# Norming the next image on GpSimd instead of VectorE

## What was changed

For images 1 to 15 the norm moves to GpSimd. Each half is done in three operations, with a wait between them: subtract the mean and multiply by the inverse deviation, multiply by the gain, add the shift into xpad. The first half stands behind the inverse sums of the fourth chunk (qc 3), the second behind those of the fifth (qc 4), ahead of the small operation token_rstd2. VectorE keeps the norm of image 0 alone.

```diff
--- before.py
+++ after.py
@@ -694,6 +694,21 @@
                         g.indirect_dma_start(routed[:, :], bass.IndirectOffsetOnAxis(ap=slot[:, a, col:col + 1], axis=0),
                                              xhat2[:, k, :], None).then_inc(sent, 16)
 
+            def image_normed(i, h):
+
+                rows = lambda a: a.rearrange("p (a b) -> p a b", b=SW)
+                if h == 0:
+                    pool.wait_ge(img_rstd, i + 1)
+                    for part in range(2):
+                        pool.wait_ge(scr_w[part], 16 * i)
+                    pool.wait_ge(xn_flat, 2 * i)
+                g.tensor_scalar(x_sb[:, h, :], x_sb[:, h, :], img[:, 0:1], img[:, 5:6], ALU.subtract, ALU.mult
+                                ).then_inc(xg_sb, 1)
+                pool.wait_ge(xg_sb, 2 + 4 * (i - 1) + 2 * h + 1)
+                g.tensor_tensor(x_sb[:, h, :], x_sb[:, h, :], lng[:, h, :], ALU.mult).then_inc(xg_sb, 1)
+                pool.wait_ge(xg_sb, 2 + 4 * (i - 1) + 2 * h + 2)
+                g.tensor_tensor(interior(h), rows(x_sb[:, h, :]), rows(lnb[:, h, :]), ALU.add).then_inc(xn_sb, 1)
+
             for i in range(B):
                 unpad_image(pool, i)
                 if i:
@@ -712,6 +727,8 @@
                     inverse_wide(i, qc)
                     if qc == 2 and i + 1 < B:
                         image_rstd(pool, i + 1)
+                    if qc in (3, 4) and i + 1 < B:
+                        image_normed(i + 1, qc - 3)
                     if qc == TPC:
                         token_rstd2(i, 0)
                 token_rstd2(i, 1)
@@ -796,22 +813,18 @@
                 dve.wait_ge(stat_ps, 2 * i + 2)
                 v.tensor_scalar(img[:, 4:5], bank(at_bank)[0:HALF, 1:2], 1e-5, None, ALU.add).then_inc(img_veps, 1)
 
-            def gain(i, h):
-                if i == 0 and h == 0:
+            rows = lambda a: a.rearrange("p (a b) -> p a b", b=SW)
+
+            def gain(h):
+                if h == 0:
                     dve.wait_ge(w_ld["ln"], 32)
                 v.scalar_tensor_tensor(out=x_sb[:, h, :], in0=x_sb[:, h, :], scalar=img[:, 0:1],
                                        in1=lng[:, h, :], op0=ALU.subtract, op1=ALU.mult).then_inc(xg_sb, 1)
 
-            def shift(i, h):
+            def shift(h):
                 if h == 0:
-                    dve.wait_ge(img_rstd, i + 1)
-                    dve.wait_ge(xg_sb, 2 * (i + 1))
-                    if i:
-
-                        dve.wait_ge(xn_flat, 2 * i)
-                        for h2 in range(2):
-                            dve.wait_ge(scr_w[h2], 16 * i)
-                rows = lambda a: a.rearrange("p (a b) -> p a b", b=SW)
+                    dve.wait_ge(img_rstd, 1)
+                    dve.wait_ge(xg_sb, 2)
                 v.scalar_tensor_tensor(out=interior(h), in0=rows(x_sb[:, h, :]), scalar=img[:, 5:6],
                                        in1=rows(lnb[:, h, :]), op0=ALU.mult, op1=ALU.add).then_inc(xn_sb, 1)
 
@@ -821,10 +834,10 @@
             deviation(0, 4)
             variance(0, 4)
             for h in range(2):
-                gain(0, h)
+                gain(h)
             dve.wait_ge(setup_pool, 4)
             for h in range(2):
-                shift(0, h)
+                shift(h)
             dve.wait_ge(setup_pool, 7)
             v.tensor_copy(ident_g[:, 0:HALF], ident[0:HALF, 0:HALF])
             v.tensor_tensor(block_mask[:, :], mask_wide[:, 0:2 * W], mask_wide[:, 2 * W:P], ALU.max)
@@ -1209,9 +1222,7 @@
                 image_steps = {6: lambda: stats(i + 1, 0), 8: lambda: stats(i + 1, 1), 10: lambda: stats(i + 1, 2),
                                12: lambda: (stats(i + 1, 3), partition_mean(i + 1)),
                                15: lambda: deviation(i + 1, pass_bank(passage(i).stat[0])),
-                               18: lambda: variance(i + 1, pass_bank(passage(i).stat[1])),
-                               20: lambda: gain(i + 1, 0), 22: lambda: gain(i + 1, 1),
-                               25: lambda: shift(i + 1, 0), 27: lambda: shift(i + 1, 1)}
+                               18: lambda: variance(i + 1, pass_bank(passage(i).stat[1]))}
                 splits = []
                 if i + 1 == B:
```

## What the kernel has to compute

```python
mu = jnp.mean(x, axis=(1, 2, 3), keepdims=True)
var = jnp.mean((x - mu) ** 2, axis=(1, 2, 3), keepdims=True)
xn = (x - mu) * jax.lax.rsqrt(var + EPS) * ln_g + ln_b
Q = _proj(xn, wq_p, bq_p, wq_d, bq_d)
K = _proj(xn, wk_p, bk_p, wk_d, bk_d)
V = _proj(xn, wv_p, bv_p, wv_d, bv_d)
...
return jnp.einsum('bcij,oc->boij', out, w_f) + b_f[None, :, None, None] + xn
```

## Where the time went without the edit

| | |
|---|---|
| median of three executions | 3578.33 us |
| the profiled execution | 3575.47 us |
| its span in the profile | 3573.7 us |
| TensorE busy | 3160.0 us (88%) |
| VectorE busy | 2340.1 us (65%) |
| ScalarE busy | 1836.0 us (51%) |
| GpSimd busy | 1088.3 us (30%) |
| mean granted clock of TensorE | 0.943 |

### One profiled run, no edit

One profiled execution on the slowest core, in us unless ns is written; L12 is line 12 of the kernel. 1 busy time (PEld: TensorE's weight loads), 2 busy tenths in 40 slices (PEclk: granted clock), 3 DMA queues, 4 the chain that ended last, 5 costly groups with the idle time before them and its releaser, 6 DMA issues. The chain is left out here.

```text
span 3573.7 us, 72996 instructions
## 1 busy us (share of the span) xinstructions
PE 3160.0 (88%) x26642; PEld 2424.0 (68%) x26642; DVE 2340.1 (65%) x5963; ACT 1836.0 (51%) x3868; POOL 1088.3 (30%) x1542
## 2 busy tenths in 40 slices
PE   4898898988989889898898988974999999999995
PEld 1666566665666656666566665653888888888885
DVE  3777677676766767667677676766455656565664
ACT  0546365463654636546365463643555555555553
POOL 2121202202022020220202202022356565565654
PEclk9999899999989999899999998987999999999998
DMA  7446434364443644436444364440234333333332
GB/s 182 112 107 166 109 106 125 103 163 110 110 120 105 164 107 109 121 104 157 116 109 122 108 161 107 105 138 27 60 93 124 107 120 111 110 107 118 113 114 87
DMA packets 231513, 414.46 MB, mean 116 GB/s; under 512 B 66775, under 2 KB 130199, under 8 KB 230089
## 3 DMA queue, kind: packets, MB, share of 16 engines
q1 hardware_dynamic: 202478, 357.62, 37.3%
q0 software_dynamic: 24576, 50.36, 4.6%
q10 hardware_dynamic: 4107, 1.81, 0.3%
HBM read 242.82 MB, written 117.71 MB: 101 GB/s over the span
## 5 line engine op out<-in xcount | busy, mean ns | idle before, releaser
L952 DVE TENSOR_REDUCE minus_max<-ps 128x1 f32<-128x128 f32 (+7 forms) x768 | 575.8, 750 | 307.1 <-PE ps L1685 300.6
L1384 ACT ACTIVATE p_sb<-ps,minus_max 128x128 f32<-128x128 f32 (+7 forms) x768 | 567.8, 741 | 166.8 <-DVE minus_max L952 164.2
L1695 PE MATMUL ps<-ident,p_sb 128*128 128x128 f32 x3456 | 551.7, 285 | 31.5 <-ACT p_sb L1384 9.2
L1683 PE MATMUL ps<-KS,QS 96*128 96x512 f32 (+3 forms) x1152 | 428.2, 429 | 125.2 <-DMA QS<-QKh 86.3
L1271 DVE TENSOR_TENSOR g_lo<-g,g_hi 128x512 fp32r<-128x512 f32 x402 | 297.9, 741 | 333.3 <-ACT g_hi L1509 332.0
L1508 ACT ACTIVATE g<-ps,bcur 128x512 f32<-128x512 f32 x402 | 276.6, 688 | 419.7 <-PE ps L1875 419.7
L681 POOL COPY inverse_wide<-inverse_sums 128x192 f32<-128x192 f32 x128 | 44.7, 349 | 1354.9 <-DVE inverse_sums L974 1354.9
L1695 PEld LDWEIGHTS ps<-ident,p_sb 128*128 128x128 f32 x3456 | 382.3, 145 | 80.7 <-issue 34.3
L1891 PE MATMUL ps<-w_all,g_hi 128*128 x1608 | 434.5, 351 | 0.0
L1399 ACT ACTIVATE PT<-ps 128x512 f32<-128x512 f32 (+3 forms) x640 | 340.8, 533 | 166.8 <-PE ps L1695 157.6
L1563 PE MATMUL ps<-ring,wconv 125*32 125x512 f32 (+1 forms) x3072 | 357.3, 605 | 17.3 <-DMA ring<-padded_scratch 17.3
(11 more groups left out here) (277 smaller groups left out, 5686.2 us busy)
## 6 DMA issues: line engine op xcount, KB each, us to landing
ring<-padded_scratch SPq DMA_DIRECT2D x576, 204.0 KB
routed_rows<-zero_rows SPq DMA_DIRECT2D x67, 384.0 KB, 5.0
xgt<-routed_rows SPq DMA_DIRECT2D x67, 384.0 KB, 4.0
expert_rows<-y_rows SPq DMA_DIRECT2D x67, 384.0 KB, 2.9
KS<-QKh SPq DMA_DIRECT2D x128, 192.0 KB, 4.0
QS<-QKh SPq DMA_DIRECT2D x128, 192.0 KB, 3.9
padded_scratch<-xpad SPq DMA_DIRECT2D x32, 435.0 KB, 3.6
x_sb<-x SPq DMA_DIRECT2D x16, 768.0 KB
```

Of the source, the lines that this page charges most:

```text
L952: v.tensor_reduce(nmx[:, qc, h:h + 1], score_place(n), AX, ALU.max, negate=True).then_inc(mx_sb, 1)
L1384: a.activation(p_sb[n % NP][:, 0:P * (qc + 1)], score_place(n), ACT.Exp, bias=nmx[:, qc, h:h + 1], accum_out=ls[:, qc, h:h + 1]).then_inc( ...
L1683: t.matmul(o[:, k0:k0 + keys], QS[0:96, h, P * qc:P * (qc + 1)], KS[0:96, h, k0:k0 + keys], start=True, stop=k0 + keys < P * (qc + 1), ski ...
L1695: last = t.transpose(bank(pass_bank(piece))[:, P * k:P * (k + 1)], p_sb[n % NP][:, P * (k0 + k):P * (k0 + k + 1)], ident[:, :])
```

## On the chip

The edit hardly moved the run time (-0.28%).

The changed kernel takes 3571.56 us against 3581.48 us, medians of 20 executions each; the ratio is 0.9972, 95% interval 0.9962 to 0.9982. That is 10 us less (6 to 14 us). The profiled execution took 3569.17 us, its span is 3567.4 us.

The account below looks back on a forecast made before the run. VectorE was taken to bound the norm stretch: moving 5.1 us per image off it leaves TensorE the limit, saving 1.0 us per image, 15 us in all, for a forecast of 3563 us, range 3554 to 3577.

Parts of the forecast that it names:

- VectorE sets the pace here, and its relief shortens attention: In each image's norm stretch of attention, VectorE was taken as the fullest engine, busy 12.05 of 12.60 us.
- Four operations, 5.1 us, on the path: For each of fifteen images, four norm operations of 1.27 us leave VectorE where it is the fullest engine.
- 1.0 us per image at the likeliest, with TensorE the limit at 11.3 to 11.6 us: Without the norm VectorE needs 7 us of the 12.60 us stretch and TensorE limits; 15 us saved in all.
- A half takes GpSimd at most 7 us: GpSimd's operations of 1024 columns take 2.3 us each, at its 1568-column addition's pace; inverse sums are not held up.
- The ring loads end near 1262 and 8 us of slack are left: Ring loads queue behind the later second half, ending near 1262 instead of 1250; the last pair is read at 1270.39.
- The way to a slower kernel, GpSimd and VectorE hindering each other in SBUF with late loads behind it: Later ring loads reach the convolutions late, 2 us per image, about 3608 us; chance of any slower result 0.08.

## Afterwards

### Why the prediction was right in direction and high in size

Main cause of the result: the gains of the norm, two operations of 1.27 us on VectorE in units 20 and 22 of each image's attention, and of these two the second. It stood between TensorE's scores and their row maximum: the maximum started 7.33 us after the third chunk's inverse sums, and 6.15 us after them with the norm moved to GpSimd; ScalarE's exponentials waited 1.28 us for it, and TensorE 0.73 us for them. With the two gains alone left out the kernel took 3569.62 us against 3583.08 us before (ratio 0.9964), and the stretch that holds them, from the third to the fourth inverse sums, fell from 9.63 to 9.12 us, as with the whole change (3571.56 us against 3581.48 us, ratio 0.9972).

**"VectorE sets the pace here, and its relief shortens attention": right.** With the whole norm left out and nothing given to GpSimd, the stretches from the third to the fourth and from there to the fifth inverse sums fell from 9.63 and 10.70 us to 9.12 and 10.56 us, 0.65 us per image. The change reached 0.63 us; over fifteen images that is 9.5 us, and 10 us (6 to 14) were measured, in a second set of ten executions 15 us (7 to 21).

**"Four operations, 5.1 us, on the path": right for one of the four.** The two shifts at units 25 and 27 cost nothing. With the gains gone and the shifts still there, that stretch took 10.56 us with VectorE busy 10.09 us of it; with the shifts gone too it took 10.56 us. A busy share of 96% looked like a bottleneck and was not one. The gain at unit 20 delayed nothing either: the row maximum behind it still waited 0.30 us for TensorE's scores, and VectorE's operations kept their distance from the third inverse sums up to the gain at unit 22. By contrast the second shift, moved to unit 33, cost 0.39 us per image, though VectorE was less busy there (9.01 of 11.67 us from the fifth to the sixth inverse sums before). The share does not tell which operation is waited for.

**"1.0 us per image at the likeliest, with TensorE the limit at 11.3 to 11.6 us": the step that failed.** The term was 0.63 us. The forecast took nearly all of TensorE's idle time (1.34 us) for VectorE's. TensorE's idle time between the third and the fifth inverse sums fell only from 2.21 to 1.76 us, and with the norm left out the same waits were left: 1.0 us for exponentials, 0.5 us for ScalarE's copies out of PSUM, 0.3 us for the image's statistics. The wait for ScalarE's copies rose from 0.2 to 0.5 us as the wait behind VectorE shrank. So of what is left 1.5 us ends on ScalarE, which is busy 16.21 of 19.69 us; but ScalarE itself waited 0.42 us for TensorE before one of these copies, and no run tests whether a faster ScalarE would shorten the stretches. A part of the miss in the total is the base: the forecast of 3563 us started from 3578.33 us, the median of three executions, where twenty gave 3581.48 us.

**"A half takes GpSimd at most 7 us": wrong, and harmless.** It took 8.7 us. The two operations with two tensors took 2.37 and 2.38 us, as the pace of the 1568-column addition said (2.3 us), but the operation with one tensor and two scalars per partition took 3.78 us. It ended 1.4 us before the next inverse sums. The Trainium skill, GPSIMD Engine Reference, section 3.1, gives 4497 ns for an addition of 2048 float elements; half of it, 2.25 us as an estimate, is near the 2.37 and 2.38 us of the two-tensor operations here. The same page of the Trainium skill, section 4.1, says that an operation with one input runs roughly at line rate: the copy of 1024 columns at 1.04 us agrees, the tensor_scalar at 3.78 us does not, and the measurement decides.

**"The ring loads end near 1262 and 8 us of slack are left": wrong for the last pair.** The shift by the later second half was right within a microsecond (issue at 1224.39), in part by luck: the half took 1.7 us longer than its bound and started 1 us earlier than forecast (1215.01, not 1216). With the same issue time but the norm still on VectorE (second shift at unit 33, loads from 1224.56) the loads ran at 215 GB/s over their first 34.9 us and were done ahead of the store of the tokens, which was issued at 1262.80 and landed after 4.1 us. In the changed kernel they ran at 190 GB/s over as long, attention ended earlier, and the store came at 1259.31 while they still ran; the two shared the DMA engines until 1268, and the store landed after 10.2 us. The sum had neither the rate, which differs from one transition and one execution to the next, nor the store. How much of the later end is due to each was not tested. With all loads another 12 us later, the first and the fourth pair of heads waited, and the time rose to 3704.89 us; from the moments when these pairs became ready the changed kernel's reserves are about 7.6 and 3.2 us at that run's rate, an estimate, and the first pair is ready near 1238 where 1233 was forecast. In the first transition, where the loads ran at 160 to 167 GB/s in one execution, the reserve was used up: a wait of 5.3 us, the granted clock at its lower level (0.50, 1.2 GHz) over the 5.3 us behind it, and a transition of 83.3 us against 74.5. In a second profile of the same kernel the loads ran at 182 to 190 GB/s there and the wait was 0.2 us.

**The way to a slower kernel, GpSimd and VectorE hindering each other in SBUF with late loads behind it: not in this kernel, though each half of it exists.** GpSimd's norm holds up one small VectorE operation (see the last section), and it is worth 0.02 us per image at most in the two stretches. Loads 12 us later with VectorE's work unchanged (the second shift moved to unit 33) gave 3582.80 us against 3583.08 us before. The edge is near, as the run with 12 us more shows: 3.4% slower.

Two things stay open. Issuing the first half's loads ahead of the second write gave up the whole gain (ratio 1.0002), though the stretches of attention stayed short; 8.5 us of TensorE's waits there have no releaser in the profile. And with the second shift at unit 33, the 0.39 us per image that it costs, 5.9 us in all, are not in the total (at most 3 us more): whether later loads bring something outside of the two stretches is not shown.

### What to carry to other kernels

An engine that is busy 96% of a stretch is the limit only for the operations that someone waits for. Before moving work off it, look at each operation's neighbour: where what follows it still waits for another engine, the operation is free (the gain at unit 20), and where what follows it starts at once and the wait for that reaches the engine that sets the time, it costs (the gain at unit 22). Then look what would end the freed wait next; here waits for ScalarE's copies took back 0.3 of 0.7 us. Cutting suspect operations to one column, one group at a time, shows what their removal brings. When work moves to a slower engine, follow the transfers that start after it up to the next transfer in the queue, and plan the reserve from the lowest rate on record: here it shrank where slow loads met a store that used to run alone.

### What the runs showed of the hardware

GpSimd's arithmetic holds up an operation of VectorE that has no data in common with it. VectorE's timeline in the changed kernel, while GpSimd's addition into xpad runs from 1210.75 to 1213.13:

```profile
1212.02 0.18 DVE L927 BATCH_NORM_AGGREGATE tmv<-tstat 128x2 f32<-128x6 f32 x1
1212.24 0.92 DVE L929 TENSOR_SCALAR rstd<-tmv 128x4 f32<-128x4 f32 x1
1213.07 0.94 DVE L965 TENSOR_REDUCE minus_max<-ps 128x1 f32<-128x768 f32 x1
```

The addition of a constant to four columns takes 0.17 us elsewhere and 0.92 us here, and it ends as GpSimd's operation ends, in each of the fifteen images (0.91 to 0.95 us). Its busy time over the kernel is 22.3 us, 64 operations, where 0.17 us each would be 11 us. The reductions and copies out of PSUM beside it keep their times. The Trainium skill, GPSIMD Engine Reference, section 1, says that GpSimd's SBUF interfaces are shared with VectorE and contended by VectorE's instructions in a two-port mode or with two SBUF inputs. By the Trainium skill, VectorE: DVE Perf Modes, section "Mode 2×_2P", a tensor_scalar from SBUF is of the kind that can use both ports. The trace agrees in that this one is held up and the operations with a PSUM source are not; it does not show the mode itself.

While the 36 ring loads run, 7.3 MB in pieces of the same sizes, the DMA engines move from 160 to 224 GB/s over stretches of 10 us at the same busy share of 0.78, and differ from one execution to the next at the same place: over the 34.9 us from the issue of the loads of the first transition, 166 GB/s in one execution of the changed kernel and 187 GB/s in the other, 200 GB/s with the second shift at unit 33.
